# Experts' running counts: two wide products and four small sums in place of fourteen narrow products

**Profiler page.** The page is one execution under the profiler, slowest core; times in us unless marked ns, Lnnn a source line. Parts: engine busy times, 40 slices in busy tenths (PEclk is TensorE's granted clock), DMA queues, the critical chain, the costliest instruction groups (busy, mean ns, idle before and its releaser), DMA issues. The chain is left out here.

```text
span 1053.9 us, 19296 instructions
## 1 busy us (share of the span) xinstructions
PE 971.2 (92%) x6486; PEld 684.4 (65%) x6486; DVE 767.0 (73%) x2238; ACT 684.1 (65%) x1731; POOL 713.2 (68%) x614
## 2 busy tenths in 40 slices
PE   2869999999999999999999999999999867999980
PEld 2546676667666766676667666666766545999980
DVE  4658878877888788878888888798789643444435
ACT  4548867886878687858886878688678612333323
POOL 4757776787777777877887788778877612555561
PEclk9789999999999999999999999999999987999995
DMA  4950000010000000000100000000100102444417
GB/s 152 322 161 22 22 32 11 25 36 29 27 24 27 29 26 24 33 23 26 36 27 27 26 26 27 29 24 28 36 19 25 43 12 69 119 122 134 132 55 249
DMA packets 62242, 60.98 MB, mean 58 GB/s; under 512 B 11143, under 2 KB 46254, under 8 KB 61888
## 3 DMA queue, kind: packets, MB, share of 16 engines
q1 hardware_dynamic: 57536, 52.12, 15.7%
q0 software_dynamic: 4608, 7.62, 2.2%
HBM read 40.26 MB, written 21.31 MB: 58 GB/s over the span
## 5 line engine op out<-in xcount | busy, mean ns | idle before, releaser
L620 DVE CUSTOM_DVE_ANT_0 bank_s<-bank_s,hidden 128x128 f32<-128x128 f32 (+3 forms) x512 | 239.7, 510 | 94.0 <-PE bank_s L880 93.5
L741 ACT ACTIVATE prob<-bank_s,negm 128x128 f32<-128x128 f32 (+3 forms) x512 | 263.3, 523 | 10.0 <-DVE negm L620 10.0
L451 POOL TENSOR_TENSOR swp<-sc,sinw 128x512 f32<-128x512 f32 x128 | 162.3, 1289 | 107.2 <-DVE sc L693 107.2
L880 PE MATMUL bank_s<-qkT 64*128 64x128 f32 (+3 forms) x1024 | 209.0, 485 | 0.0
L430 POOL TENSOR_TENSOR rot<-rot,swp 128x512 f32<-128x512 f32 x128 | 171.7, 1362 | 45.4 <-DVE rot L655 44.1
L921 PE MATMUL bank_t<-ident,prob 128*128 128x128 f32 x1280 | 189.9, 279 | 4.9 <-DVE probT L599 4.0
L444 POOL TENSOR_TENSOR rstd<-ssv,half 128x16 f32<-128x16 f32 x64 | 186.8, 2919 | 5.0
L764 ACT ACTIVATE raw<-bank_m 128x384 f32<-128x384 f32 x248 | 121.5, 490 | 98.7 <-PE bank_m L902 98.6
L921 PEld LDWEIGHTS bank_t<-ident,prob 128*128 128x128 f32 x1280 | 143.2, 141 | 35.7 <-DVE probT L599 20.5
L942 PE MATMUL bank_o<-probT,raw 128*64 128x512 f32 (+3 forms) x1024 | 154.1, 444 | 7.6 <-DVE outT L609 7.0
L942 PEld LDWEIGHTS bank_o<-probT,raw 128*64 128x64 f32 x1024 | 68.8, 138 | 106.8 <-issue 89.2
(11 more groups left out here) (138 smaller groups left out, 1595.9 us busy)
## 6 DMA issues: line engine op xcount, KB each, us to landing
invT<-inverse SPq DMA_DIRECT2D x128, 128.0 KB, 2.8
w<-in_w SPq DMA_DIRECT2D x32, 256.0 KB, 2.9
packed<-empty SPq DMA_DIRECT2D x10, 516.0 KB, 5.8
xe<-packed SPq DMA_DIRECT2D x16, 322.5 KB, 3.6
results<-empty SPq DMA_DIRECT2D x8, 512.0 KB, 6.7
inverse<-rinvT SPq DMA_DIRECT2D x256, 1.0 KB
rows<-results SPq DMA_DIRECT2D x16, 256.0 KB, 5.3
x<-in_x SPq DMA_DIRECT2D x8, 256.0 KB, 2.8
```

Source lines behind the costliest of these rows:

```text
L451: last = g.tensor_tensor(out=dst[:, :, :, lo:lo + D // 2], in0=src[:, :, :, hi:hi + D // 2], in1=tab[:, :, None, lo:lo + D // 2].to_broadc ...
L620: v.tensor_tensor_reduce(out=bank_s[:, q % 2, h, 0:(q + 1) * P], in0=bank_s[:, q % 2, h, 0:(q + 1) * P], in1=hidden[:, T - (q + 1) * P:T], ...
L741: return a.activation(prob_tile(h, q), bank_s[:, q % 2, h, 0:(q + 1) * P], ACT.Exp, scale=-1.0, bias=negm[:, q, h:h + 1], accum_out=psums[ ...
L880: last = t.matmul(bank_s[:, q % 2, h, 0:keys], qkT[D * h:D * h + D, par, 0, q * P:keys], qkT[D * h:D * h + D, par, 1, 0:keys], start=True, ...
```

**Starting point.**

- median of three runs: 1057.36 us
- profiled execution: its own time, its span: 1055.64 us, 1053.9 us
- TensorE matmul busy: 971.2 us (92%), 6486 instructions
- VectorE busy: 767.0 us (73%), 2238 instructions
- ScalarE busy: 684.1 us (65%)
- GpSimd busy: 713.2 us (68%)
- mean granted TensorE clock: 0.964

**Computes.**

```python
x = x + attention(layernorm(x))                      # 16 heads, causal
logits = layernorm(x) @ router_w.T + router_b        # 4096 tokens x 16 experts
vals, idx = top_k(logits, 2); gates = softmax(vals)
oh  = (idx.reshape(-1)[:, None] == arange(16))       # one-hot of the choices
pos = cumsum(oh, axis=0) - 1                         # running count of each expert
kept = pos < 640                                     # the rest is dropped
packed[expert, pos] = layernorm(x) rows              # scatter
out = gelu(packed @ w1 + b1) @ w2 + b2               # per expert
x = x + sum of the two gated rows of each token      # gather
```

**Modification.** The fourteen products of 16 columns become two: one of `onesb` with 80 columns, one of `before` with 64, both into the same bank. The second operand of the first is new: `passed`, five blocks of 16 columns, of which block i holds each expert's choices summed over tiles 0 to i-1 of the same row (block 0 stays zero). VectorE makes it by four sums over 32, 64, 96 and 128 elements per row, in `pick_experts`, between `pick` and `either`.

```diff
+        passed = sba("passed", [P, TPB + 1, E], BF16)
...
+                g.memset(passed[:, 0, :], 0.0)
...
                     dve.wait_ge(s_pick, b + 1)
+                    wait(dve, s_counts, b)
+                    with nc.allow_low_precision(reason="whole numbers up to 4"):
+                        for i in range(1, TPB + 1):
+                            v.tensor_reduce(out=passed[:, i, :], in_=pick[:, :, 0:i, :].rearrange("p k t e -> p e k t"),
+                                            axis=AX.XY, op=ALU.add)
                     v.tensor_tensor(out=either[:, :, :], in0=pick[:, 0, :, :], in1=pick[:, 1, :, :],
                                     op=ALU.add).then_inc(s_either, 1)
...
                     pe.wait_ge(s_either, b + 1)
-                    for i in range(TPB):
-                        for j in range(i + 1):
-                            t.matmul(bank_o[:, i * E:(i + 1) * E], (before if j == i else onesb)[:, :], either[:, j, :],
-                                     start=(j == 0), stop=(j == i), skip_group_check=True)
-                    for j in range(TPB):
-                        last = t.matmul(bank_o[:, TPB * E:(TPB + 1) * E], onesb[:, :], either[:, j, :],
-                                        start=(j == 0), stop=(j == TPB - 1), skip_group_check=True)
+                    t.matmul(bank_o[:, 0:(TPB + 1) * E], onesb[:, :], passed[:, :, :].rearrange("p t e -> p (t e)"),
+                             start=True, stop=False, skip_group_check=True)
+                    last = t.matmul(bank_o[:, 0:TPB * E], before[:, :], either[:, :, :].rearrange("p t e -> p (t e)"),
+                                    start=False, stop=True, skip_group_check=True)
                     last.then_inc(s_counts, 1)
```

**Outcome.** Run time stayed within half a per cent, up by 0.2%.

The changed kernel takes 1059.17 us (median of 13 runs, 1058.04 to 1060.59) against 1057.08 us for the kernel before in as many runs (1055.79 to 1058.28): a ratio of 1.002, 95% interval 1.0012 to 1.0029. It is 2.1 us slower. The profiled executions span 1056.5 us and 1053.9 us, some 2.5 us apart.

A forecast was written before the change was run, and what follows sets the result against it. TensorE, busiest, and VectorE were taken to be on the path, in a loop with ScalarE. Saving 2.2 us against 1.7 and 0.3 lost gave about -0.2 us: 1057.1 us, 8 times in 10 between 1055.2 and 1059.4.

The forecast's parts named there:

- The direct sum: Attention and tail together: -2.2 + 1.7 + 0.3, about -0.2 us, no change that shows.
- 2.2 us saved on TensorE in the attention: Stage 3: two wider products take about 0.12 us instead of 0.44, saving 0.32 us in each of seven sequences.
- 1.7 us lost there behind VectorE's sums: Stage 2: of 0.58 us of sums, 0.24 delays the peaks, the copy and TensorE's transposes, in each of seven sequences.
- 0.3 us lost in the tail: Last sequence's tail: sums add 0.58 us unhidden, against about 0.27 off VectorE's 0.64 us wait for the counts.
- One term: Four sums on VectorE: 0.10, 0.13, 0.16 and 0.19 us, 0.58 together, at about 1 ns per further element.
- VectorE's idle 0.34 us: Stage 2, after picking the experts: VectorE idles until TensorE has the next scores; 0.34 us of the sums fits there.
- The step that failed: After the tail: the sum of about -0.2 us was taken as the whole effect, with no term for the experts.
- The rival: Strided sums cost about 1.0 us per sequence, giving near 1060.4 us; slower by over 0.2% had chance 0.15.

**Why the prediction failed.**

**The direct sum was right within a few tenths, in part by luck.** The prediction set 2.2 us saved on TensorE in the attention against 1.7 us lost there behind VectorE's sums, and 0.3 us lost in the tail, where the last sequence's router and counts run with nothing beside them. With the sums alone added (in a kernel that loads each expert's token rows, its slots, early enough that nobody waits for them), the attention took 1.69 us more, which is the 1.7. (The attention is taken from ScalarE's squares of the step at about 108 us to those of the step at about 815; with that mark it went from 707.55 to 709.24 us.) From that kernel to the full change, also without such waits, it went from 709.24 to 707.28 us, so the two products save 2.0 us over seven sequences, 0.28 each, where 0.32 was predicted. So the attention comes out a little shorter, as the same marks show in the plain kernels; before:

```profile
107.78 1.06 ACT L790 ACTIVATE sq<-raw 128x1024 f32<-128x1024 f32 x1
815.47 1.06 ACT L790 ACTIVATE sq<-raw 128x1024 f32<-128x1024 f32 x1
```

and after:

```profile
107.98 1.06 ACT L797 ACTIVATE sq<-raw 128x1024 f32<-128x1024 f32 x1
815.26 1.06 ACT L797 ACTIVATE sq<-raw 128x1024 f32<-128x1024 f32 x1
```

That is 707.69 us before and 707.28 us after, 0.4 us less.

**One term was mis-sized.** The sums were put at 0.58 us, from about 1 ns per further element. They take 0.77 us up to the next operation. In the rows of the changed kernel, kept apart by shape (mean ns of one in the second number), 96 elements more cost 172 ns, 1.8 ns each:

```profile
L567 DVE TENSOR_REDUCE passed<-pick 128x16 bf16<-128x128 f32 x8 | 2.9, 359 | 0.0
...
L567 DVE TENSOR_REDUCE passed<-pick 128x16 bf16<-128x32 f32 x8 | 1.5, 187 | 0.3
```

A reduction of 128 contiguous elements to 8 takes 286 ns in the kernel before; this one, which gathers each of 16 outputs with a stride, 359. No run tells the stride from the number or the type of the outputs. In the tail the sums therefore cost 0.76 us against 0.24 saved on the wait for the counts, 0.5 us net instead of 0.3; with the 0.4 us less in the attention that makes about 0.1 us net in the traces, where -0.2 was predicted. In the attention it did not show, and that is luck. The prediction took VectorE's idle 0.34 us for all the room; but in the changed kernel the peaks start 0.13 us after `either` (796.17 to 796.30 us), where before they waited 0.57 us for the scores (795.57 to 796.14), so the room was 0.44. Sums of 0.77 us thus made the peaks 0.33 us later against the scores, and of that the loop passed on 0.24 per sequence, just what was predicted. Why it kept the rest is not shown.

**The step that failed was the last one: that what comes behind the tail shifts and does not change.** The prediction took the sum of attention and tail, -2.2 + 1.7 + 0.3, for the whole effect; the experts had no term in it, and no reason was given for that. The main cause of the measured 2.1 us is waits in the experts, whose code is untouched: TensorE waits for loads of expert slots that land late. With those loads issued ahead of the load of each expert's second weights, so that from expert 2 on (the first is expert 0) nobody waits for them, the changed kernel takes 1054.84 us and the kernel before 1054.31, 0.5 us apart (95% interval about -0.1 to 0.9) instead of 2.1; so some 1.6 us of the 2.1 are these waits. In the profiled executions the stretch from expert 2 to expert 15 took 115.01 us after and 112.89 before, and 110.97 in both kernels with the earlier load. The measured 1059.17 us still lies in the predicted range of 1055.2 to 1059.4, near its upper end, but by luck: the one way to a longer time that the prediction named was costlier sums, not the experts.

**What moved the waits is the length of TensorE's instruction stream.** In four traces a slot load took 1.2 to 2.3 us from its first packet to its last; where a 16 KB fetch of TensorE's instructions fell into its start, it took 2.5 to 3.5. From expert 3 on it is issued 4.1 us before TensorE wants it and lands 3.6 us after the issue as a median, so the slow ones are waited for, 0.3 to 1.4 us each: all ten of these in the four traces were. Such a fetch comes with every 256 or so instructions of TensorE; 192 instructions fewer put the fetches at other experts, three waits instead of two, 3.1 us instead of 1.4. With 32 idle products added at the start of the kernel before, 64 instructions, which leaves the stream at the same place in its blocks, the slow loads and the waits stood at the changed kernel's three experts and the time rose by 1.1 us (ratio 1.0011, interval 1.0002 to 1.002). With 96 idle products added to the changed kernel, 192 instructions, they stood where the kernel before has its two, with a third of 0.26 us, and the time was 1.0006 of before (0.9997 to 1.0016). So the places of the waits follow the stream; of the time, these two runs show a part. The Trainium skill (Runtime: NRT & Kernel Launch, section "Instruction fetch mechanics") says that instructions come in blocks of 16 KiB, 256 instructions, over a DMA queue of the engine's own, and that the cost of crossing a block is "mostly hidden". The traces agree on the block, with packets of 16,384 bytes; for TensorE's own issue nothing here speaks against the second, but the load next to the fetch pays.

**What stays open.** The 1.1 us of the moved fetches alone and the 0.5 us of direct cost make 1.6 of 2.1 us; the intervals are wide enough for the rest, and no run tells whether the 0.3 us by which the experts start later changes the waits as well. With the stream filled up again the median was still 1.1 us over that of the kernel before on the same chip (1057.39 against 1056.26 us), so it is open how much of the time that gave back. Why one packet of 16 KB delays a load of 322.5 KB by over 1 us is not shown either; those beside the late loads were themselves 0.9 to 1.6 us under way.

**The rival came near the time for the wrong reason.** The prediction's strongest other outcome had strided sums of 1.0 us per sequence and 1060.4 us. The sums were slower than taken, but 0.77 us, and the attention did not get longer.

**What to carry to other kernels.**

A sum over the instructions that a change touches gives its direct cost; where a later stage needs transfers that land with little to spare (here 0.5 us), adding or removing some hundred instructions on an engine can move more than that sum, by moving its instruction fetches against the transfers. Look for waits on a DMA that come at irregular repeats of a regular loop, and give that transfer an earlier issue: here three lines in another place were worth 2 us (0.9981), more than the change, and made the two variants comparable. To test two variants within 0.2% of each other, level the length of the instruction streams or remove the tight waits first.

**What the runs showed of the hardware that was not expected.**

- One 16 KB instruction packet at the start of a 322.5 KB load stretches it from a median of 1.6 us (42 loads without a fetch of TensorE's, 1.16 to 2.29) to between 2.45 and 3.45 us (12 loads) in four traces; two more loads met a fetch only at their end and took 1.40 and 1.45 us. Five of the 42 overlap an 8 KB packet of the other instruction queue instead; they took 2.10 to 2.21 us.
- Products that nobody reads, run from 3.1 to 4.1 us where TensorE idles until 8.4 us, make the kernel 1.1 us slower (interval of the ratio 1.0002 to 1.002), with waits moved to other experts 900 us later.
- On VectorE, a sum over two strided axes cost 1.8 ns per further element, where a contiguous one of 1,024 elements takes 1218 ns, 1.2 each with all its fixed part.
